# A graph-attention kernel: each unit of edges gathered once into a ring of 40, and destination one-hots made by TensorE, ScalarE and VectorE

## What was changed

In the passes of 256 columns (`by_unit`) each unit is gathered once, in unit order, into a ring of 40 units. Every place of the walk finds its unit's place in that ring from a table made in the preparation and loaded into registers. GpSimd waits for the unit two back to land before it issues the next, and counts it in one semaphore (`landed`). The scaled rows go to separate buffers (`parts`), so that the gathered rows stay as they are. The source logits of all layers are copied, unit by unit. The wide passes keep their ring of four groups.

The one-hot by node is no longer kept in SBUF as bytes: the first node phase writes it to DRAM in bf16, and each edge pass loads it per group, in two buffers. In that phase the destination numbers are spread over the partitions by a matmul with a row of ones in place of a DMA that broadcasts them; ScalarE (Abs, then Relu) and VectorE (is_equal) make the matrix in turn for even and odd groups.

```diff
-        rows = [tmp(f"rows{r}", [P, GROUP, CW]) for r in range(ring)]
+        if by_unit:
+            units = tmp("units", [P, UNIT_RING * UROW])
+            parts = tmp("parts", [P, 2, GROUP, CW])
...
+            def landed(k):
+                pool.wait_ge(*st[f"rows{k % ring}"].at(16 * UNIT * (k // ring + 1)))
+                pool.sem_inc(st["landed"].sem, 1)
+            if by_unit:
+                for k in range(UNITS):
+                    free = k - UNIT_RING + BLOCKS - 1
+                    if free >= 0:
+                        pool.wait_ge(*st["message_act"].at(len(act_steps) * (free // GROUP_UNITS + 1)))
+                        if dve_steps:
+                            pool.wait_ge(*st["message"].at(len(dve_steps) * (free // GROUP_UNITS + 1)))
+                    pool.sem_inc(st["gathering"].sem, 1)
+                    if k >= AHEAD:
+                        landed(k - AHEAD)
+                    for j in range(UNIT):
+                        at = (k % UNIT_RING) * UROW + j * L.row
+                        gather(units[:, at:at + L.row], sb["src_by_tile"][:, UNIT * k + j:UNIT * k + j + 1],
+                               st[f"rows{k % ring}"].sem)
...
+                from_units = units_of(mybir.EngineType.DVE, g)
+                dve.wait_ge(*st["landed"].at(units_needed(v, g)))
+                for k, unit in enumerate(from_units):
+                    tiles = slice(k * UNIT, (k + 1) * UNIT)
...
+                        m = v.tensor_copy(by_tile(el[:, p, 0:R8])[:, tiles, :], unit[:, :, F:F + H])
+                m.then_inc(st["el"].sem, 1)
...
+                sp.wait_ge(*st["er_ps"].at(g - 1))
+                sp.dma_start(onehot_T[:, p, :, :].rearrange("p s e -> p (s e)"),
+                             io["onehot_T"][bass.ds(g * P, P), :]).then_inc(st[f"turned{p}"].sem, 16)
...
-            def turned(g):
-                act.wait_ge(*st["er_ps"].at(g))
-                nc.scalar.activation(onehot_T[:, :, :].rearrange("p s e -> p (s e)"),
-                                     sb["onehot_T"][:, bass.ds(g * GE, GE)], ACT.Copy).then_inc(
-                                         st["turned_sb"].sem, 1)
...
-                    v.tensor_scalar(sb["onehot_T"][:, bass.ds(g * GE, GE)], dst_bcast[:, p, :], sb["lane"][:, 0:1],
-                                    None, ALU.is_equal).then_inc(st["oh_used"].sem, 1)
+                for g, p, k in groups_at(behind)[1:]:
+                    for half in range(2):
+                        dve.wait_ge(*st["oh_spread"].at(2 * g + half + 1))
+                        v.tensor_scalar(of_nodes[:, p, half * 512:(half + 1) * 512], ps_dst[half][:, :],
+                                        sb["lane"][:, 0:1], None, ALU.is_equal).then_inc(st["oh_used1"].sem, 1)
...
+                        for half in range(2):
+                            act.wait_ge(*st["oh_spread"].at(2 * g + half + 1))
+                            nc.scalar.activation(apart[:, half, :], ps_dst[half][:, :], ACT.Abs,
+                                                 bias=minus_lane[:, 0:1]).then_inc(st["oh_used0"].sem, 1)
+                        nc.scalar.drain()
+                        nc.scalar.activation(of_nodes[:, p, :], apart[:, :, :].rearrange("p h e -> p (h e)"),
+                                             ACT.Relu, scale=-1.0, bias=1.0).then_inc(st["oh_made"].sem, 1)
...
+                    for g, p, k in groups_at(behind):
+                        pe.wait_ge(*st[f"oh_in{p}"].at(16 * (k + 1)))
+                        for half in range(2):
+                            pe.wait_ge(*(st["oh_used0"].at(2 * k + half + 1) if p else
+                                         st["oh_used1"].at(2 * (k - 1) + half + 1)))
+                            nc.tensor.matmul(ps_dst[half][:, :], one_row[:, :],
+                                             dst_row[:, p, half * 512:(half + 1) * 512], start=True,
+                                             stop=True).then_inc(st["oh_spread"].sem, 1)
```

More of the change, by code:

```diff
@@ L108 @@
 MAX_RING = 4
+UNIT_RING = 40
+AHEAD = 2
 class Slot:
@@ L168, in prepare @@
         block_i = tmp("block_i", [P, WALK_ROWS], I32)
+        turn_f = tmp("unit_turn", [P, WALK_ROWS])
+        past = tmp("unit_past", [P, WALK_ROWS])
+        at_i = tmp("unit_at_i", [P, WALK_ROWS], I32)
+        need_i = tmp("unit_need_i", [P, WALK_ROWS], I32)
         src_rows = tmp("src_rows", [P, WALK_ROWS, UE], I32)
@@ L230, in _ @@
             act.dma_start(sb["block_of"][0:1, :], io["walk_block"][0:WALK].unsqueeze(0)).then_inc(s_bi, 16)
+            act.wait_ge(s_t, 3)
+            with nc.allow_non_contiguous_dma(reason="one number per unit"):
+                for name, numbers in (("walk_unit_at", at_i), ("walk_unit_need", need_i)):
+                    act.dma_start(io[name].rearrange("(k p) -> p k", p=P), numbers[:, :]).then_inc(s_b, 16)
+            act.wait_ge(s_b, 48)
+            for name in ("unit_at", "unit_need"):
+                act.dma_start(sb[name][0:1, :], io["walk_" + name][0:WALK].unsqueeze(0)).then_inc(s_bi, 16)
             act.wait_ge(s_g[1], 16 * WALK_ROWS)
@@ L254, in _ @@
             act.wait_ge(s_pen, 16 * (1 + WALK_ROWS))
-            act.wait_ge(s_bi, 16)
+            act.wait_ge(s_bi, 48)
         @blk.gpsimd
@@ L289, in _ @@
             v.tensor_scalar(block_f[:, :], block_f[:, :], float(P), None, ALU.mult)
+            v.tensor_scalar(need_i[:, :], unit_f[:, :], 1.0, None, ALU.add)
+            v.tensor_scalar(turn_f[:, :], unit_f[:, :], float(UNIT_RING), None, ALU.is_ge)
+            v.drain()
+            for turn in range(2, -(-UNITS // UNIT_RING)):
+                v.tensor_scalar(past[:, :], unit_f[:, :], float(turn * UNIT_RING), None, ALU.is_ge)
+                v.drain()
+                v.tensor_tensor(turn_f[:, :], turn_f[:, :], past[:, :], ALU.add)
+                v.drain()
+            v.scalar_tensor_tensor(turn_f[:, :], turn_f[:, :], -float(UNIT_RING), unit_f[:, :], ALU.mult, ALU.add)
+            v.drain()
+            v.tensor_copy(at_i[:, :], turn_f[:, :]).then_inc(s_t, 1)
             dve.wait_ge(s_att, 16)
@@ L449, in node_phase @@
         psum_t = [c.enter_context(nc.psum_tensor(f"n{n}_ps_hT{k}", [P, 512], F32)) for k in range(R)]
-        psum_f = [c.enter_context(nc.psum_tensor(f"n{n}_ps_proj{k}", [P, 1024], F32)) for k in range(2)]
+        psum_f = [c.enter_context(nc.psum_tensor(f"n{n}_ps_proj{k}", [P, 1024 if n else 512], F32)) for k in range(2)]
         if L:
@@ L458, in node_phase @@
             GE = GROUP * P
-            dst_bcast = tmp("dst_bcast", [P, 2, GE], BF16)
+            dst_row = tmp("dst_row", [1, 2, GE], BF16)
+            one_row = tmp("one_row", [1, P], BF16)
+            minus_lane = tmp("minus_lane", [P, 1])
+            apart = tmp("apart", [P, 2, GE // 2])
+            ps_dst = [c.enter_context(nc.psum_tensor(f"ps_dst{k}", [P, GE // 2], F32)) for k in range(2)]
             flat = tmp("onehot_bytes", [P, 2, GROUP, P], U8)
+            of_nodes = tmp("onehot_nodes", [P, 2, GE], BF16)
         split = min(512, L.proj) if L else 0
@@ L750, in slot_of_four @@
                     v.bn_aggr(small[:, t0.b, 6:8], small[:, t0.b, 0:6]).then_inc(st["variance0"].sem, 1)
+            if n == 0:
+                v.memset(one_row[:, :], 1.0)
+                v.tensor_scalar(minus_lane[:, :], sb["lane"][:, :], -1.0, None, ALU.mult)
+                v.drain().then_inc(st["oh_consts"].sem, 1)
             if prev:
@@ L837, in slot @@
                                          ACT.Copy).then_inc(st["table_sb"].sem, 1)
-                for g, p, _ in groups_at(behind):
+                for g, p, k in groups_at(behind):
+                    if p == 0:
+                        act.wait_ge(*st["oh_out0"].at(32 * k))
+                        for half in range(2):
[5 more added lines that the diff above has]
+                                             ACT.Relu, scale=-1.0, bias=1.0).then_inc(st["oh_made"].sem, 1)
                     act.wait_ge(*st["oh_flat"].at(g + 1))
@@ L875, in slot @@
                         mm.then_inc(st["proj_ps"].sem, 1)
+                    for g, p, k in groups_at(behind):
+                        pe.wait_ge(*st[f"oh_in{p}"].at(16 * (k + 1)))
[5 more added lines that the diff above has]
+                                             stop=True).then_inc(st["oh_spread"].sem, 1)
+                if n == 0:
+                    pe.wait_ge(*st["oh_consts"].at(1))
                 slots_of_nodes(slot, pe, n)
@@ L905, in edge_pass @@
     EL_COLUMNS = P if R8 > 32 else R8
-    copied = L.edge_term or H > 1
     wide = CW > 512
+    by_unit = not wide
     ring = MAX_RING
+    UROW = UNIT * L.row
     sum_bufs = 2 if wide else 4
@@ L914, in tmp @@
             return c.enter_context(nc.sbuf_tensor(f"e{n}_{name}", shape, dt))
-        rows = [tmp(f"rows{r}", [P, GROUP, CW]) for r in range(ring)]
+        if by_unit:
+            units = tmp("units", [P, UNIT_RING * UROW])
+            parts = tmp("parts", [P, 2, GROUP, CW])
```

(92 more changed lines are left out.)

73 lines of the change are left out of this document (41 added, 32 removed).

## What the kernel has to compute

```python
feat = (x @ W).reshape(n, H, D)
e = leaky_relu(el[src] + er[dst])               # one logit per edge and head
m = segment_max(e, dst)
ex = exp(e - m[dst])
alpha = ex / segment_sum(ex, dst)[dst]
out = segment_sum(alpha[:, :, None] * feat[src], dst)
```

## Baseline

| What | Value |
|---|---|
| device time, median of 3 | 4338.7 us |
| profiled execution: its own time / its span | 4343.25 us / 4341.5 us |
| granted TensorE clock, mean | 0.815 |
| busy TensorE, VectorE, ScalarE, GpSimd | 3484.2, 2829.3, 2534.0, 2629.4 us |
| gathers (L993) | 2640, 947 ns each, 2499.0 us |
| matmuls of the sums (L1217) | 7040, 468 ns each, 2290.1 us |
| widening of the one-hot by node (ScalarE, L1264) | 330, 1054 ns each, 348.0 us |
| DMA | 650.25 MB, 150 GB/s |

### One profiled run, no edit

One profiled execution on the slowest core, in us unless ns is written; L12 is line 12 of the kernel. 1 busy time (PEld: TensorE's weight loads), 2 busy tenths in 40 slices (PEclk: granted clock), 3 DMA queues, 4 the chain that ended last, 5 costly groups with the idle time before them and its releaser, 6 DMA issues. The chain is left out here.

```text
span 4341.5 us, 78141 instructions
## 1 busy us (share of the span) xinstructions
PE 3484.2 (80%) x15162; PEld 2494.2 (57%) x15163; DVE 2829.3 (65%) x9332; ACT 2534.0 (58%) x7613; POOL 2629.4 (61%) x2900
## 2 busy tenths in 40 slices
PE   0458989668999986889876989865999995689994
PEld 0236666436777765666654666643777774456663
DVE  7867777777888874444444455566778788454445
ACT  0147777438999974555534555533788872355552
POOL 0267777347777715777735777734777760577772
PEclk9977777778999996776787677777999998677766
DMA  4754444347777723444455444446777763444444
GB/s 169 218 149 127 128 128 128 90 148 223 218 218 218 219 81 105 120 119 120 120 134 145 118 120 119 119 118 198 223 221 221 220 193 84 107 120 120 119 119 130
DMA packets 330843, 650.25 MB, mean 150 GB/s; under 512 B 70969, under 2 KB 199322, under 8 KB 330202
## 3 DMA queue, kind: packets, MB, share of 16 engines
q0 software_dynamic: 155168, 467.51, 39.2%
q1 hardware_dynamic: 165344, 172.72, 13.4%
q10 hardware_dynamic: 10202, 8.69, 0.6%
HBM read 590.86 MB, written 57.78 MB: 149 GB/s over the span
## 5 line engine op out<-in xcount | busy, mean ns | idle before, releaser
L993 POOL DMA_INDIRECT e_rows<-dram_rows_table,src_of x2640 | 2499.0, 947 | 1158.4 <-issue 721.3
L1217 PE MATMUL e_ps_sum<-e_rows,e_onehot 128*128 128x260 f32 (+3 forms) x7040 | 2290.1, 468 | 44.2 <-DVE acc L1115 34.4
L1217 PEld LDWEIGHTS e_ps_sum<-e_rows,e_onehot 128*128 128x128 f32 x7040 | 1473.1, 226 | 326.5 <-issue 66.6
L1296 ACT ACTIVATE e_rows<-e_rows 128x64 f32<-128x64 f32 (+3 forms) x5500 | 1611.2, 378 | 0.2
L1264 ACT ACTIVATE e_onehot_T<-onehot_nodes 128x1024 bf16 (+1 forms) x330 | 348.0, 1054 | 1018.3 <-PE e_ps_logits L1187 965.7
L1115 DVE TENSOR_TENSOR acc<-acc,e_ps_sum 128x520 f32 (+3 forms) x1320 | 672.2, 509 | 268.4 <-PE e_ps_sum L1217 127.0
L1033 DVE TENSOR_TENSOR_SCAN e_ps_logits<-e_pens,e_ps_logits 8x128 f32<-8x128 bf16 (+2 forms) x330 | 138.0, 418 | 442.0 <-PE e_ps_logits L1177 439.7
L1303 ACT ACTIVATE e_onehot<-e_bytes_in 128x1024 f32<-128x1024 uint8 x330 | 345.4, 1047 | 44.3 <-PE e_ps_sum L1217 44.3
L1095 DVE TENSOR_TENSOR e_rows<-e_rows,e_ps_weights 128x512 f32<-128x512 f32 (+1 forms) x660 | 343.6, 556 | 0.0
L872 PE MATMUL n_ps_proj<-n_wx,n_hT 128*128 128x258 f32 (+5 forms) x1100 | 329.8, 445 | 0.0
L859 PE MATMUL n_ps_hT<-ident,n_h 128*128 128x128 f32 x400 | 85.2, 320 | 277.5 <-DVE n_h L562 210.2
(11 more groups left out here) (162 smaller groups left out, 3429.7 us busy)
## 6 DMA issues: line engine op xcount, KB each, us to landing
e_rows<-dram_rows_table,src_of POOLq DMA_INDIRECT x2640
e_bytes_in<-dram_onehot SPq DMA_DIRECT2D x330, 128.0 KB
e_pens<-dram_pen SPq DMA_DIRECT2D x1265, 8.0 KB
n_dst_bcast<-dram_dst_local SPq DMA_DIRECT2D x55, 256.0 KB, 3.9
ea_in<-in_edge_attr SPq DMA_DIRECT2D x4, 3136.0 KB, 10.9
dram_rows_table<-n_tb SPq DMA_DIRECT2D x75, 128.5 KB, 2.8
dram_x_mid<-n_x_out SPq DMA_DIRECT2D x75, 128.0 KB, 2.3
n_in_x<-dram_x_mid SPq DMA_DIRECT2D x75, 128.0 KB, 2.6
```

The costliest lines, as they stand in the source:

```text
L993: nc.gpsimd.indirect_dma_start(out=rows[r][:, s, 0:L.row], out_offset=None, in_=io[f"rows{n}"][:, :], in_offset=bass.IndirectOffsetOnAxis( ...
L1217: mm = nc.tensor.matmul(ps_sum[k % sum_bufs][:, 512 * h:512 * h + HALF], onehot[:, q, s, :], rows[r][:, s, HALF * h:HALF * (h + 1)], start ...
L1296: m = nc.scalar.activation(R[:, s, h * D:(h + 1) * D], R[:, s, h * D:(h + 1) * D], ACT.Copy, scale=R[:, s, F + h:F + h + 1])
```

## On the chip

Slower: a run takes 3.8% more time than it did.

The changed kernel takes 4502.4 us (median of 4 runs, 4495.65 to 4516.78) against 4337.8 us: slower by 3.83%, ratio 1.0383 with a 95% interval of 1.0357 to 1.0409. Its profiled execution took 4516.78 us, with a span of 4514.9 us.

The account below looks back on a forecast made before the run. The prediction took the gather queue to bound every edge pass: 4338.7 − 114 (one-head passes) − 10 (eight-head) − 8 (wide) + 28 (node phase) + 4 (preparation) = 4239 us, 8 in 10 between 4150 and 4320 us.

Parts of the forecast that it names:

- The gathers bound every edge pass: Edge passes of the kernel before: 440 gathers at 1.24 us need 548 us, which is the pass; TensorE idles for rows.
- the gain of 38 us forecast for each of them: Three one-head passes: 392 gathers instead of 440 save 38 us each, 114 us together.
- the cost of the register loads and copies: Eight-head pass: VectorE, busy 7.0 us per group, gets four copies for one plus register loads, so only 10 us gained.
- The way to slower that the forecast named: GpSimd stalls 0.3 us per unit, eight-head pass 30 us longer, node phase 60 us longer: 4400 us; slower at 0.13.
- follows only nearly: One-head passes: TensorE, busy 8.6 us per group at clock 0.71, nearly keeps up with gathering at 9.1 us per group.
- The first node phase was sized at 28 us: First node phase: chain through one pair of PSUM banks adds 1 us for each of 28 slots; preparation adds 4 us.
- GpSimd's wait for the unit two back: Passes of 256 columns: waiting for the unit two back to land costs 0.05 us per unit, 10 us a pass.
- the 8 forecast: Both wide passes: ScalarE loses a 1.05 us widening per group, but gathers' 548 us stand close beneath; 8 us saved.

## Afterwards

### Why the prediction was wrong

The forecast was 4239 us, a gain of 100 us; the kernel lost 165. The main cause is VectorE's new way to the source logits: it loads the places of four units and a count into registers and makes four small copies, between the end of a group's exponents and the transpose with which TensorE opens the next group. With that block replaced by one copy from a fixed tile, and the gathering by unit kept, the kernel took 4270.9 us, 232 us less than the changed kernel and 1.5% less than the kernel before. With VectorE loading the count and waiting for it again, but still with one copy and no places to load, it took 4316.7 us, so 186 of the 232 us hang on the load of the places and the three further copies.

- **"The gathers bound every edge pass": held, but the next limit lies close beneath.** With one gather in eight left out of the kernel before, the passes of 256 columns fell from 541 to 505–513 us, and with the change's gathers but without VectorE's block the one-head passes stood at 506 to 511 us. So the gain of 38 us forecast for each of them was nearly right as a ceiling (30 to 36 us). The block took it away and more: these passes took 553 to 571 us.
- **The step that failed is the cost of the register loads and copies.** The forecast charged the one-head passes nothing for them, although in two of the three VectorE had copied no logits before, and judged the eight-head pass by VectorE's busy time, 7.0 us of a group of nearly 10, as if 2 us more would fit. But VectorE is in a ring with TensorE: exponents, logits, transpose, scans, and back. Counted from the last instruction of the exponents, TensorE has about 1.2 us of sums left at full clock. Logits that were ready after 0.2 us or 1.05 us left the pass at 511 or 514 us; the change's were ready after 2.0 us, and it took 558 us. In the eight-head pass, where VectorE also loads registers for its messages, the pass grew by 68 us instead of shrinking by 10; without the block it took 536 us. The way to slower that the forecast named held register loads in the eight-head pass, at 30 us, and still saw the one-head passes gain 20 us together; they lost 58.
- **The clock moved with the block.** In the first one-head pass TensorE's granted clock averaged 0.68 in the changed kernel (0.69 and 0.71 in two more kernels with the same pass) and 0.78 without the block; 0.71 before, so against the kernel before it hardly differs. In the changed kernel's trace 26 of the 54 groups ran at the half clock from end to end and took 11.2 us on average; the others took 9.5 us, as long as the groups of the kernel without the block (52 of 9.6 us, and only 2 at the half clock). The forecast reckoned with a TensorE that "follows only nearly" and put no price on it. How much of the 47 us between these two passes is the chain and how much the lower clock that came with it, no run separates.
- **The first node phase was sized at 28 us, with 4 us for the preparation, and the two cost 50.** With the gathers put back along the walk and all else of the change kept, the kernel took 4388.4 us: its first pass began at 308 us instead of 258, and its passes had the old length. The mechanism was the one forecast, a chain of TensorE, ScalarE, TensorE and VectorE through one pair of PSUM banks, only at 2 us a slot instead of 1: a median of 7.07 us against 5.1 us. Counting the stores apart, so that VectorE waits for none it needs not, gave nothing (4505.1 us), and spreading the even group early on top of it gave 41 us (4464.2 us), 1.4 us a slot.
- **GpSimd's wait for the unit two back was put at 10 us a pass and came out larger, though not on the changed kernel's path.** There GpSimd stood 28 to 32 us of each one-head pass waiting for landings, and its last gather still ended 50 to 68 us before the pass's last scan. Without VectorE's block it stood so for 34 to 48 us a pass of 256 columns, and in the one-head passes the gathers, 520 to 526 us from the first to the last where the forecast had 500, then set the length. A kernel without this wait was not run.
- **The wide passes gave 3 us of the 8 forecast.** ScalarE's busy time in the first fell from 536 to 486 us, and the pass only from 575 to 572: ScalarE's time did not set the length of the pass.

### What to carry to other kernels

An engine's busy share does not say whether new work fits on it: find the instruction behind which the work is put and the one that waits for its result, and see how much of another engine's work covers the stretch between. Here about 1.2 us was free at full clock and the block took 2.0. An instruction whose address is looked up while the kernel runs must be charged for loading that address into registers; where the loads can stand elsewhere in the instruction order, away from the stretch that others wait for, that is the first thing to try (no run here did). And a long wait in a row (1.8 us per slot for a store) can lie beside the path: what ends last decides.

### What the runs showed of the hardware

A register load by VectorE (TENSOR_LOAD) mostly took 0.31 to 0.36 us in the changed kernel's trace, with a median of 0.34 us. Two of them, with the arithmetic on their values, left VectorE idle for 1.25 us, and the profile puts that idle time down to "issue". The Trainium skill (DMA: Bandwidth & Descriptors, section "Latency and other measured facts") gives a floor of about 600 ns for tensor_load; the single loads here are shorter, and for them the measurement decides.

In the first node phase the granted clock was 0.50 in the changed kernel and 1.00 in the kernel that only had its gathers put back, with the same instructions in that phase. TensorE was busy 120.4 and 120.0 us of 198 us all the same, and the first pass began 4 us apart. So the granted share did not show in the times of TensorE's instructions there, and whether the phase would gain by a faster TensorE is not shown.
